# Moving the bf16 splits of B and K to TensorE products with minus the identity, and 31 more VectorE tiles to GpSimd, in a selective-scan kernel

### Which function is being tuned?

```python
x = x + layernorm(mamba(layernorm(x)))        # 4096 tokens, 256 features
x = x + layernorm(ffn(layernorm(x)))          # attention, 16 heads, then 8 experts

# inside mamba: 512 inner channels, 16 states
x_ssm = silu(conv(x_ssm))
dt, B, C = split(x_ssm @ x_proj_w.T)          # 16 + 16 + 16 columns
delta = softplus(dt @ dt_proj_w.T + dt_proj_b)
h = exp(delta * A) * h + (delta * x_ssm) * B  # one scan over the 4096 tokens
y = sum_over_states(h * C) + x_ssm * Dp
out = (y * silu(z)) @ out_proj_w.T + residual

# inside attention
q, k, v = src @ Wq + bq, src @ Wk + bk, src @ Wv + bv
```

### What does the change do?

- The states in which DVE makes all four tiles of dBx by itself go from six of 16 (0, 3, 9, 11, 14, 15) to two (9, 11), and the very first state. So POOL makes the fourth tile 111 times, where it made it 80 times.
- B's parts: ACT rounds PSUM to the first part, PE adds minus that part to the same bank, ACT rounds again, PE again, ACT again. DVE's two subtractions for each chunk are gone.
- K's parts are made in the same way, one half (128 of 256 key channels) after the other, in the bank SIDE. The full-precision copy of K in SBUF and POOL's two subtractions for each chunk are gone. The half-by-half steps lie in states 14 and 15 and in state 0 of the next chunk. Values use the bank ROW.
- For the last chunk the halves of K are taken side by side; DVE rounds the parts of q from PSUM with the bias added, and PE takes them away; the last chunk's values come after both.
- The residual load, the store of K, the features' eviction and the silu of the gate are moved to other states.

```diff
-VECTOR_ALONE = 0, 3, 9, 11, 14, 15
+VECTOR_ALONE = 9, 11
 def shared(u):
-    return u % NS not in VECTOR_ALONE
+    return u > 0 and u % NS not in VECTOR_ALONE
...
 # SyncE
-                if s == 4 and c:
+                if s == 1 and c:
                     load_residual(c - 1)
                 if s == 1 and c >= 2:
                     store_v(c - 2)
-                if s == 4 and c >= 2:
                     store_k(c - 2)
...
 # GpSimd
-            def key_rest(c):
-                pool.wait_ge(k_hi, c + 1)
-                nc.gpsimd.tensor_tensor(k_full[:, :, :], k_full[:, :, :], k_parts[:, 0, :, :], ALU.subtract).then_inc(k_rest, 1)
-            def key_last(c):
-                pool.wait_ge(k_mid, c + 1)
-                nc.gpsimd.tensor_tensor(k_parts[:, 2, :, :], k_full[:, :, :], k_parts[:, 1, :, :], ALU.subtract).then_inc(k_ready, 1)
...
 # VectorE
-            def b_remainder(c):
-                dve.wait_ge(b_hi, c + 1)
-                dve.wait_ge(xp_ready, c + 1)
-                nc.vector.tensor_tensor(bank[0:PART_ROWS, SIDE, :], bank[0:PART_ROWS, SIDE, :], b_parts[:, c % 2, :],
-                                        ALU.subtract).then_inc(b_rest, 1)
-            def b_last(c):
-                lo = slice(2 * PART_STEP, 3 * PART_STEP)
-                dve.wait_ge(b_mid, 2 * (c + 1))
-                nc.vector.tensor_tensor(b_parts[lo, c % 2, :], bank[lo, SIDE, :], xp_mid[lo, :], ALU.subtract).then_inc(parts_ready, 1)
...
+            for n in range(SPLITS):
+                for j in range(KT):
+                    if n:
+                        dve.wait_ge(q_less, KT * (n - 1) + j + 1)
+                    else:
+                        dve.wait_ge(q_ps, j + 1)
+                    nc.vector.tensor_scalar(q_parts[n][:, j, :], bank[:, KT + j, :], q_b[:, j:j + 1], None,
+                                            ALU.add).then_inc(q_parts_ready, 1)
...
 # ScalarE
+            def split_b(c, n):
+                rows = slice(PART_STEP * n, PART_STEP * (n + 1))
+                if n:
+                    act.wait_ge(b_less, (SPLITS - 1) * c + n)
+                elif c >= 2:
+                    act.wait_ge(rows_ps, NS * (c - 1))
+                nc.scalar.activation(b_parts[rows, c % 2, :], bank[rows, SIDE, :], ACT.Copy).then_inc(b_part, 1)
+            def key_part(c, j, n, b):
+                if n:
+                    act.wait_ge(k_less, less_by(c, j, n - 1))
+                else:
+                    act.wait_ge(k_ps, KT * c + j + 1)
                     act.wait_ge(k_out, 16 * SPLITS * KT * c)
+                nc.scalar.activation(k_parts[:, n, j, :], bank[:, b, :], ACT.Identity, bias=k_b[:, j:j + 1]).then_inc(k_part, 1)
...
                 decay(n)
+                if s == 0 and c >= 2:
+                    key_part(c - 2, 1, 1, SIDE)
+                if s == 10 and front:
+                    split_b(c + 1, 1)
+                if s == 15 and back:
+                    key_part(c - 1, 0, 2, SIDE)
                 decay(n + 1)
-                if s == 0 and front:
-                    feature_rows(c + 1, 0, SIDE)
+                if s == 0 and c >= 2:
+                    key_part(c - 2, 1, 2, SIDE)
-                if s == 1 and c >= 2:
-                    keys_again(c - 2)
                 if s == 10 and front:
-                    b_middle(c + 1)
+                    split_b(c + 1, 2)
-                if s == 14:
+                if s == 15:
                     gates(c)
-                if s == 15 and back:
-                    keys_first(c - 1)
                 if ahead:
                     decay(n + 2)
                 if s == 14 and back:
-                    keys(c - 1, 0, SIDE)
-                if s == 15 and back:
-                    values(c - 1, 0, SIDE)
+                    key_part(c - 1, 0, 0, SIDE)
                 if ahead:
                     decay(n + 3)
                 if s == 0 and front:
+                    feature_rows(c + 1, 0, SIDE)
                     feature_rows(c + 1, 1, ROW)
                 if s == 14 and back:
-                    keys(c - 1, 1, ROW)
+                    key_part(c - 1, 0, 1, SIDE)
+                    values(c - 1, 0, ROW)
                 if s == 15 and back:
+                    key_part(c - 1, 1, 0, SIDE)
                     values(c - 1, 1, ROW)
...
 # TensorE
+            def less_b(c, n):
+                pe.wait_ge(b_part, SPLITS * c + n + 1)
+                pe.wait_ge(xp_ready, c + 1)
+                rows = slice(PART_STEP * n, PART_STEP * (n + 1))
+                for m in range(n + 1, SPLITS):
+                    last = nc.tensor.matmul(bank[PART_STEP * m:PART_STEP * (m + 1), SIDE, :], minus[rows, rows],
+                                            b_parts[rows, c % 2, :], start=False, stop=True, skip_group_check=True)
+                last.then_inc(b_less, 1)
+            def key_less(c, j, n, b):
+                pe.wait_ge(k_part, parts_by(c, j, n))
+                nc.tensor.matmul(bank[:, b, :], minus[:, :], k_parts[:, n, j, :], start=False, stop=True,
+                                 skip_group_check=True).then_inc(k_less, 1)
...
                 if u + 1 < STATES:
                     state_row(u + 1)
+                if s == 0 and c >= 2:
+                    key_less(c - 2, 1, 0, SIDE)
+                    key_less(c - 2, 1, 1, SIDE)
                 if s == 0 and front:
                     feature_rows(c + 1, 0, SIDE)
                     feature_rows(c + 1, 1, ROW)
...
                 if s == 10 and front:
+                    less_b(c + 1, 0)
+                    less_b(c + 1, 1)
                     step_input(c + 1, 0, ROW)
                     step_input(c + 1, 1, SIDE)
...
                 if s == 14 and back:
                     keys(c - 1, 0, SIDE)
-                    keys(c - 1, 1, ROW)
+                    key_less(c - 1, 0, 0, SIDE)
+                    values(c - 1, 0, ROW)
                 if s == 15 and back:
-                    values(c - 1, 0, SIDE)
+                    key_less(c - 1, 0, 1, SIDE)
+                    keys(c - 1, 1, SIDE)
                     values(c - 1, 1, ROW)
                 if u:
                     add_state(u - 1)
```

More of the change, by code:

```diff
@@ L124, with key_order, parts_by, less_by @@
 LAST = CT - 1
-VECTOR_ALONE = 0, 3, 9, 11, 14, 15
+VECTOR_ALONE = 9, 11
 def shared(u):
-    return u % NS not in VECTOR_ALONE
+    return u > 0 and u % NS not in VECTOR_ALONE
 def shared_before(u):
     return sum(shared(v) for v in range(u))
+KEY_ORDER = tuple((j, n) for j in range(KT) for n in range(SPLITS))
+LAST_KEY_ORDER = tuple((j, n) for n in range(SPLITS) for j in range(KT))
+def key_order(c):
+    return LAST_KEY_ORDER if c == NCH - 1 else KEY_ORDER
+def parts_by(c, j, n):
+    return SPLITS * KT * c + 1 + key_order(c).index((j, n))
+def less_by(c, j, n):
+    return (SPLITS - 1) * KT * c + 1 + [x for x in key_order(c) if x[1] < SPLITS - 1].index((j, n))
 def mamba_stage(nc, a, scr):
@@ L165, in mamba_stage @@
         select = sb("select", [PART_ROWS, NS, P], BF16)
+        minus = sb("minus", [P, P], BF16)
         xin = sb("xin", [P, TT, D])
@@ L198, in mamba_stage @@
         value_rows = block_out
-        def x1_rows(c):
-            return xm if c == NCH - 1 else x1c
         old = NCH % 2
-        own_src, own_srcT, q_full = xin, dx[:, old, 0:KT, :], delta[:, old, 0:KT, :]
+        own_src, own_srcT = xin, dx[:, old, 0:KT, :]
         w_q = dx[:, old, KT:2 * KT, 0:D]
@@ L221, in mamba_stage @@
          rows_ps, dBx_done, dBx_shared, dA_ready, scan_done, carry_done, hc_ready, y_added, gated,
[L222 to L226, removed]
+         mo_ps, mo_ready, z_ps, z_ready, zs_ready, x1_ready, srcT_ps, srcT_ready, k_ps, k_part, k_less,
@@ L227, in mamba_stage @@
+         v_ps, v_ready, stats_done, xr_in, rows_stored, x1_out, src_out, v_out, k_out) = [sem(n) for n in (
+             "weights_in x_in own_in own_src_in own_srcT_ps own_srcT_ready q_ps q_less q_parts_ready q_out "
+             "consts_zero consts_set select_set minus_set signs diags xT_ps xmT_ready inx_ps xs_ready conv_ps conv_steps "
+             "conv_ready xc_ready xp_ps xp_ready b_part b_less dt_ps abs_done relu_done exp_done soft_ready "
              "rows_ps dBx_done dBx_shared dA_ready scan_done carry_done hc_ready y_added gated "
-             "mo_ps mo_ready z_ps z_ready zs_ready x1_ready srcT_ps srcT_ready k_ps k_biased k_hi k_rest "
@@ L229, in mamba_stage @@
-             "k_mid k_ready v_ps v_ready stats_done xr_in rows_stored x1_out src_out v_out k_out").split()]
+             "mo_ps mo_ready z_ps z_ready zs_ready x1_ready srcT_ps srcT_ready k_ps k_part k_less "
+             "v_ps v_ready stats_done xr_in rows_stored x1_out src_out v_out k_out").split()]
         delta_ready, dx_ready = [[sem(f"{n}_{k}") for k in range(2)] for n in ("delta_ready", "dx_ready")]
@@ L331, in store_k @@
             def store_k(c):
-                sp.wait_ge(k_ready, c + 1)
+                sp.wait_ge(k_part, SPLITS * KT * (c + 1))
```

(98 more changed lines are left out.)

26 lines of the change are left out of this document (9 added, 17 removed).

### What does the profiler show before the change?

One profiled execution on the slowest core, in us unless ns is written; L12 is line 12 of the kernel. 1 busy time (PEld: TensorE's weight loads), 2 busy tenths in 40 slices (PEclk: granted clock), 3 DMA queues, 4 the chain that ended last, 5 costly groups with the idle time before them and its releaser, 6 DMA issues. The chain is left out here.

```text
span 1728.8 us, 22880 instructions; the slowest of 8 cores (1715.7 to 1728.8 us)
## 1 busy us (share of the span) xinstructions
PE 1290.1 (75%) x8380; PEld 503.4 (29%) x8380; DVE 1359.3 (79%) x1706; ACT 1013.1 (59%) x1731; POOL 872.2 (50%) x435
## 2 busy tenths in 40 slices
PE   5467676767777777767866455367799999996996
PEld 2122232322332322222322123212233333323664
DVE  3698998998998998998998995175689888871113
ACT  3667568668668668678577454204577777774220
POOL 3377787887887888888878884410000000000000
PEclk9696796996987987988978668657899999998998
DMA  3131332332242241321422331376300111000000
GB/s 81 39 83 54 62 86 63 74 104 75 63 103 82 73 108 60 112 85 45 122 62 73 99 91 50 102 175 163 118 28 29 38 37 32 25 1 1 1 0 12
DMA packets 71364, 117.07 MB, mean 68 GB/s; under 512 B 7997, under 2 KB 48325, under 8 KB 69717
## 3 DMA queue, kind: packets, MB, share of 16 engines
q1 hardware_dynamic: 70677, 114.05, 24.1%
q0 software_dynamic: 576, 1.57, 0.4%
HBM read 94.89 MB, written 20.71 MB: 67 GB/s over the span
## 5 line engine op out<-in xcount | busy, mean ns | idle before, releaser
L632 DVE TENSOR_TENSOR_SCAN mamba_hs<-m_bank,mamba_carry,mamba_dBx 128x512 f32<-128x512 f32 x512 | 621.4, 1261 | 26.3 <-issue 22.0
L509 POOL TENSOR_TENSOR mamba_hc<-mamba_hs,mamba_c_rows 128x2048 f32<-128x2048 f32 x127 | 587.6, 4626 | 86.7 <-DVE mamba_hs L632 54.9
L878 ACT ACTIVATE m_bank<-mamba_delta,mamba_a_neg 128x512 f32<-128x512 f32 x512 | 352.2, 690 | 288.0 <-DVE mamba_hs L632 285.7
L1483 ACT ACTIVATE attention_probs<-attention_bank 128x512 f32<-128x512 f32 x512 | 268.3, 602 | 179.6 <-PE attention_bank L1572 179.5
L618 DVE TENSOR_TENSOR mamba_dBx<-m_bank,mamba_dx 128x1536 f32<-128x1536 f32 (+1 forms) x128 | 247.3, 1932 | 21.1 <-PE m_bank L1113 20.9
L1135 PE MATMUL m_bank<-mamba_hc,mamba_ident 32*32 32x512 f32 x4096 | 172.8, 706 | 82.5 <-POOL mamba_hc L509 79.3
L1581 PE MATMUL attention_bank<-attention_kst,attention_qst 96*128 96x512 bf16 x512 | 206.6, 407 | 37.0 <-DMA attention_qst<-q_scratch 35.8
L1572 PE MATMUL attention_bank<-attention_qst,attention_kst 99*128 99x512 bf16 x512 | 194.9, 389 | 24.1 <-DMA attention_kst<-k_scratch 20.7
L1454 POOL COPY attention_vh<-attention_vtok 128x512 f32<-128x512 f32 x16 | 9.8, 612 | 390.7 <-PE attention_bank L1595 355.0
L1512 DVE TENSOR_REDUCE attention_mx<-attention_bank 128x1 f32<-128x512 f32 x256 | 160.4, 683 | 43.4 <-PE attention_bank L1581 43.4
L1512 DVE TENSOR_REDUCE attention_mx_early<-attention_bank 128x1 f32<-128x512 f32 x256 | 163.1, 683 | 33.6 <-PE attention_bank L1581 30.0
(11 more groups left out here) (194 smaller groups left out, 1532.9 us busy)
## 6 DMA issues: line engine op xcount, KB each, us to landing
mamba_c_rows<-rows_scratch SPq DMA_DIRECT2D x64, 512.0 KB, 4.6
mamba_b_rows<-rows_scratch SPq DMA_DIRECT2D x80, 256.0 KB, 5.9
k_scratch<-mamba_k_parts SPq DMA_DIRECT2D x48, 128.0 KB, 6.2
attention_kst<-k_scratch SPq DMA_DIRECT2D x16, 384.0 KB
mamba_xin<-in_x SPq DMA_DIRECT2D x8, 512.0 KB, 6.9
src_scratch<-mamba_srcc SPq DMA_DIRECT2D x8, 512.0 KB, 2.9
v_scratch<-mamba_xn SPq DMA_DIRECT2D x8, 512.0 KB, 6.0
attention_kst<-k_scratch SPq DMA_DIRECT2D x16, 256.0 KB
```

The lines of the kernel that those rows point to most:

```text
L509: nc.gpsimd.tensor_tensor(hc[:, u % 2, :, :], hs[:, u % 2, :, :], c_rows[:, n % C_SLOTS, u % C_GROUP:u % C_GROUP + 1, :].broadcast_to((P, ...
L632: nc.vector.tensor_tensor_scan(hs[:, u % 2, ct, :], bank[:, DA_BANKS[n % 2], :], dBx[:, u % 2, ct, :], carry[:, u % NS, ct:ct + 1], ALU.mu ...
L878: nc.scalar.activation(bank[:, DA_BANKS[n % 2], :], delta[:, c % 2, ct, :], ACT.Exp, scale=a_neg[:, ct, s:s + 1]).then_inc(dA_ready, 1)
L1483: nc.scalar.activation(probs[:, n // 2 % NP, n % 2, :], bank[:, SCORES + n % RING, :], ACT.Exp, scale=float(HD) ** -0.5).then_inc(exp_done, 1)
```

### How long did it take before?

| what | value |
|---|---|
| time, median of 3 | 1728.26 us (1727.58 to 1733.06) |
| the profiled execution's own time | 1730.55 us |
| its span, slowest core | 1728.8 us (all cores 1715.7 to 1728.8) |
| granted TensorE clock, by core | 0.843 to 0.848 |
| DVE busy | 1359.3 us, 79% |
| PE busy | 1290.1 us, 75% |
| ACT busy | 1013.1 us, 59% |
| POOL busy | 872.2 us, 50% |

### What was predicted before the run?

The prediction took DVE to set the pace in the mamba stage: 1728.3 us less 32 us of DVE work plus 15 us of new waits made 1711 us, 8 in 10 between 1700 and 1725.

### What happened to the run time?

The edit cost 1.3% of the run time.

The changed kernel is slower: the ratio to the kernel before is 1.013, with a 95% interval of 1.010 to 1.016. Its median is 1762.73 us (1746.98 to 1826.15) against 1733.06 us (1727.58 to 1817.95); the medians hold some runs in which one die ran slow, and the ratio leaves those out.

What follows compares the result with a forecast made beforehand.

Steps and rivals of the forecast that it cites:

- DVE bounds the stage, and work taken from it shortens the stage one for one: Mamba stage: DVE is 80 to 90% busy, so removing its work (tiles, B's subtractions, a little wait) saves 32 us together.
- POOL's tiles cost 1.5 us a chunk in new waits: States 14, 15 and 0: POOL's load hardly rises, but new tiles meet its other work and delay hc, 1.5 us a chunk.
- K's handovers and the sum before the gate cost 1 us a chunk: PE and ACT: six roundings a chunk in SIDE delay the next features and the last add before the gate, 1 us a chunk.
- The tail is neutral: After the last chunk: q's parts leave earlier, the last values about 2 us later, no net cost.
- The sum: Whole kernel: 1728.3 us less 32 us of DVE work plus 15 us of new waits gives 1711 us.
- The strongest way to the other side: Six handovers of K each delay ACT's next decay by 1.26 us; seven chunks lose 53 us, giving 1754 us.
- A chance of 0.09 for slower: Whole kernel: the chance given to the change being slower by over 0.3% was 0.09.

### Why was the prediction wrong?

**The main cause.** Two chains of work that feed DVE came too late in state 15, the last of each chunk, and the stall cost more than the work taken from DVE gave back. ACT and PE took their work in the order of the program in the timelines above (PE stood 2.98 us before a subtraction with a product behind it that needed nothing from ACT), so whatever stands behind a late step waits with it. In the changed kernel the first decay of the next chunk stands on ACT behind the silu of the gate and its two table loads, 4.5 us, and DVE waits 2.15 us for it in a typical chunk; it waits 2.0 us in the first chunk too, which has no keys. With the silu put back alone the time ratio was still 1.011 (1.006 to 1.016): K's parts are made by handing a PSUM bank to and fro between ACT, which rounds, and PE, which subtracts. The values' product stood on PE behind such a subtraction, and behind the values stood the bank from which the next row of B must come, so DVE waited 3.8 us for the row instead. With the silu back and the values ahead of K's steps on both engines the idle time in state 15 was gone and the ratio was 0.997 (0.995 to 0.999). With K's and q's part and the places of the values and the silu undone together, it was 1.000 (0.999 to 1.001) in place of 1.013.

**DVE bounds the stage, and work taken from it shortens the stage one for one.** The first half held. The work did go: state 10 lost 1.85 us of 9.10 and state 2 lost 0.52 us of 6.90, just as the durations say (1.38 us of B's subtractions and a short wait; 0.54 us for a tile). One for one held only where no other engine was close behind. DVE lost about 4.0 us of work and wait a chunk (1.85 us and four tiles), and the chunk grew from 124.9 to 126.7 us, so about 5.8 us of new waits and longer operations came in.

**POOL's tiles cost 1.5 us a chunk in new waits.** Too little: with them alone the chunk grew by 1.0 us though DVE did 2.1 us less, so they cost about 3.1 us, and the kernel was slower by 0.5% (0.1 to 0.9). POOL's product with C came later, and the scan and the gate wait for it. And POOL's tile for state 14 pushed its scaled inputs into the same moment as DVE's: DVE's took 2684 ns (median of eight) in place of 1192. The prediction took the sum of POOL's work, which hardly rose, for its effect. But POOL's spare time lies in the middle of the chunk, and the new tiles lie at its boundary, where POOL then had no gap.

**K's handovers and the sum before the gate cost 1 us a chunk.** This is the step that failed. Idle time of 1.05 us in state 1, where the gate waits for PE's last sum, and of 2.6 us in state 15 was measured, and neither was in the kernel before. The gate's wait, which the prediction had named, takes up the 1 us alone. The 2.6 us had no term: the prediction does not mention that the silu moves ahead of the next chunk's first decay. It knew that the row of B waits for the keys' eviction, but took the six roundings for a small addition to it, and did not follow what stands behind each of them in the order of PE and ACT.

**The tail is neutral.** It was not, and neither was the start, which the sum leaves out. The first scan began 2.5 us later: PE makes B's last subtraction only after eight dt products, so ACT waits 3.73 us for it. The stretch from the last scan to attention's first maximum took 4.4 us more, 85.7 against 81.3 us. The store of the last K waits for ACT's last rounding, which now comes behind PE's first subtractions from q, and the last values come behind all of q's subtractions. Counted from the store of the last source rows, the store of q began after 22.3 us in place of 18.3, so it did not leave earlier as forecast; the store of the last values began 1.9 us later, as forecast. The timeline of the kernel after at that place, on another core than the slowest:

```profile
1113.74 2.78 SPq L346 DMA_DIRECT2D k_scratch<-mamba_k_parts  x6
...
1116.57 1.52 SPq L392 DMA_DIRECT2D q_scratch<-mamba_dBx  x3
...
1118.13 0.50 SPq L340 DMA_DIRECT2D v_scratch<-mamba_xn  x1
...
1123.22 0.35 SPq L1405 DMA_DIRECT2D attention_own_tokens<-in_own_tokens  x1
```

Attention begins at 1123.22 us there, 28.9 us after the last source rows are stored; in the kernel before it was 25.8 us on the same core.

**The sum.** Forecast 32 us off and 15 us on, 1711 us. Measured in the spans of the profiled executions, median of the cores: 1721.1 to 1741.8 us, of which the chunks from the second to the seventh make 10.8 us (6 x 1.8), the first 1.4, the start 2.5 and the tail 4.4. Medians of parts need not add up to the median of the whole.

**The strongest way to the other side** gave 1754 us, by holding up each of six decays a chunk by a scan, 7.6 us a chunk. The ratio of 1.013 makes about 1751 us of 1728, close to it, but that is luck: DVE had no idle time at all in state 0, where two of the six roundings stand, and of the 5.8 us a chunk that came in, about 3.1 were of POOL's tiles by the run with these alone. A chance of 0.09 for slower was too small for a change that puts a chain between two engines into the busiest stretch of a third.

### What carries over to other kernels?

When work moves off the busiest engine, look at the stretch where it lands and not at the sum: the engine that takes it may have no gap left just there. When a step is split between two engines that take their work in order, list what stands behind each wait in both orders, and put what does not depend on it ahead of it. Ask the same of whatever is moved out of the way: here the silu, moved one state later, came to stand ahead of the decay that DVE needed next. The values put ahead of K's steps on both engines, with the silu back in its old state, turned 1.3% slower into 0.3% faster. A stall that moves when one operation is moved, from a decay to a row here, is a sign that a second chain stood close behind the first, and both have to be cleared.

### What did the runs show of the hardware?

DVE and POOL, when both multiply two tensors from SBUF, take turns by whole operations. In the changed kernel POOL's scaled inputs run, at one chunk's end, from 681.64 to 683.99; DVE's, issued at 682.39, end at 685.07, which is 1.08 us after POOL's end, and they take 1.19 us by themselves. POOL's tile, begun at 683.95, ends at 686.21, 1.14 us after DVE's end, and takes 1.27 us by itself. DVE's multiplication by the row of B, which reads one operand from PSUM, took 1.73 us beside POOL's product with C as well. This is what the Trainium skill says in "SBUF — State Buffer", section "SBUF: two separate sides": a DVE operation with two SBUF inputs and a GpSimd one share a pair of ports under an exclusive lock, and the loser blocks until the other is done. The numbers agree.

DVE's scaled inputs in the two kernels, minimum, median and maximum in ns, before and then after:

```profile
L607 DVE TENSOR_TENSOR mamba_dx<-mamba_delta,mamba_xc x8: 1189/1192/3249, 61.6 to 931.1; 128x1024 f32<-128x1024 f32 x8
```

```profile
L599 DVE TENSOR_TENSOR mamba_dx<-mamba_delta,mamba_xc x8: 2680/2684/3247, 62.5 to 934.7; 128x1024 f32<-128x1024 f32 x8
```

A schedule with PE on DVE's path is open to PE's clock. In one execution of the kernel after, the cores granted 0.76 took 128.7 us a chunk and those granted 0.84 took 126.0 to 126.1. A part of this shows in state 14: the same product of the values took 1.89 us at a granted clock of 1.0 (2.4 GHz) and 3.6 us at 0.5 (1.2 GHz), and only in the chunks with the second did DVE wait for the row of B, 1.2 to 1.7 us. With the values ahead of K's steps a product of up to 3.2 us, at 0.59, cost DVE nothing. Why the clock was lower in some chunks than in others was not tried.
